# Second phase of a transformer layer: integer product scaled on ScalarE and GpSimd instead of VectorE, and statistics of two tiles ahead of both aggregations

### What is the reference?

```
qkv = x @ Wqkv + bqkv;  q_l, k_l = means of 32 tokens of q, k
attn1, attn2, attn3 = softmax(q k_l'), softmax(q_l k_l'), softmax(q_l k')
out = attn1 @ (pinv(attn2, 6 iterations) @ (attn3 @ v)) @ Wout + bout
x = layernorm(x + out)                                   # YB, X1
lhs_scale = max|x| of the row / 127                      # SQ
acc = int8(round(x / lhs_scale)) @ int8(rhs / rhs_scale) # EB
z = x + acc * lhs_scale * rhs_scale                      # ZB; rhs_scale is RSC
return layernorm(z)
```

### What was edited?

ScalarE takes the integer product from PSUM with the row's scale. GpSimd multiplies it by the column scales, and then adds X1 as before. On VectorE the two statistics of the second layernorm stand together, and their aggregations follow the first tile's YB; the first layernorm makes YB of both tiles, then both statistics, then one settling copy and both aggregations.

```diff
@@ -114,8 +114,8 @@
 WORK_BANK = {s: n % 2 for n, s in enumerate(RING)}
 WORK_LAST = {s: RING[n - 2] if n >= 2 else None for n, s in enumerate(RING)}
 
-DVE_BATCH, DVE_LOOP = 132, 12
-POOL_BATCH, POOL_LOOP = 96, 12
+DVE_BATCH, DVE_LOOP = 116, 10
+POOL_BATCH, POOL_LOOP = 112, 14
 CONSTANTS = 14
 
 
@@ -430,6 +430,7 @@
                 def residual(i, s):
                     t = b * TILES + i * 2 + s
                     pool.wait_ge(z_read, t + 1)
+                    link(nc.gpsimd.tensor_tensor(ZB[:, s, :], ZB[:, s, :], RSC[:], ALU.mult))
                     nc.gpsimd.tensor_tensor(ZB[:, s, :], ZB[:, s, :], X1[:, s, :], ALU.add).then_inc(z_sum, 1)
 
                 def step(i, new, mid, old):
@@ -863,6 +864,14 @@
 
 
                 def step(i, new, mid, old):
+                    def scaled(s):
+                        t = b * TILES + (i - 2) * 2 + s
+                        act.wait_ge(f_ready, t + 1)
+                        if not (isinstance(i, int) and i == 2):
+                            act.wait_ge(stored[s], (b * DUOS + i - 2) * 16)
+                        nc.scalar.activation(ZB[:, s, :], EB[s][:], ACT.Identity, scale=SQ[:, s:s + 1]
+                                             ).then_inc(z_read, 1)
+
                     def quantised(s):
                         act.wait_ge(ft_ready, b * TILES + (i - 2) * 2 + s + 1)
                         act.wait_ge(f_ready, b * TILES + (i - 2) * 2)
@@ -911,11 +920,15 @@
                     if old:
                         quantised(0)
                         quantised(1)
+                    if old:
+                        scaled(0)
                     if new and i is not FIRST:
                         exps(i, 0)
                     if mid:
                         attended(0)
                         attended(1)
+                    if old:
+                        scaled(1)
                     if new and i is not FIRST:
                         exps(i, 1)
                     if new and i is not LAST:
@@ -1144,34 +1157,35 @@
                                                 OH[:, 2 * half:2 * half + 2, :].bitcast(F32), sub
                                                 ).then_inc(d_lo, 1)
 
-                    def scaled(s):
-                        t = b * TILES + (i - 2) * 2 + s
-                        dve.wait_ge(f_ready, t + 1)
-                        if not (isinstance(i, int) and i == 2):
-                            dve.wait_ge(stored[s], (b * DUOS + i - 2) * 16)
-                        nc.vector.scalar_tensor_tensor(ZB[:, s, :], EB[s][:], SQ[:, s:s + 1], RSC[:],
-                                                       ALU.mult, ALU.mult).then_inc(z_read, 1)
-
                     def second_stats(s):
                         dve.wait_ge(z_sum, b * TILES + (i - 2) * 2 + s + 1)
-                        link(nc.vector.bn_stats(STAT[:, 2 + s, :], ZB[:, s, :]))
-                        settle_dve()
-                        nc.vector.bn_aggr(MV[:, 2 + s, :], STAT[:, 2 + s, :]).then_inc(z_stat, 1)
-
-                    def first_stats(s):
+                        return nc.vector.bn_stats(STAT[:, 2 + s, :], ZB[:, s, :])
+
+                    def second_moments():
+                        for s in range(2):
+                            nc.vector.bn_aggr(MV[:, 2 + s, :], STAT[:, 2 + s, :]).then_inc(z_stat, 1)
+
+                    def first_sum(s):
                         t = b * TILES + (i - 1) * 2 + s
                         dve.wait_ge(e_ready, t + 1)
                         dve.wait_ge(xr_bias, t + 1)
                         if i is not SECOND:
                             dve.wait_ge(ft_ready, t - 1)
                         nc.vector.tensor_tensor(YB[:, s, :], EB[s][:], XR[:, s, :], ALU.add).then_inc(y_read, 1)
-                        dve.wait_ge(y_read, t + 1)
-                        link(nc.vector.bn_stats(STAT[:, s, :], YB[:, s, :]))
+
+                    def first_stats():
+                        for s in range(2):
+                            dve.wait_ge(y_read, b * TILES + (i - 1) * 2 + s + 1)
+                            last_stats = nc.vector.bn_stats(STAT[:, s, :], YB[:, s, :])
+                        link(last_stats)
                         settle_dve()
-                        nc.vector.bn_aggr(MV[:, s, :], STAT[:, s, :]).then_inc(y_stat, 1)
+                        for s in range(2):
+                            nc.vector.bn_aggr(MV[:, s, :], STAT[:, s, :]).then_inc(y_stat, 1)
 
                     def scales(s):
                         dve.wait_ge(x1_done, b * TILES + (i - 1) * 2 + s + 1)
+                        if old:
+                            dve.wait_ge(z_read, b * TILES + (i - 2) * 2 + s + 1)
                         link(nc.vector.tensor_reduce(AMAX[:, s:s + 1], X1[:, s, :], X, ALU.max,
                                                      apply_absolute_value=True))
                         link(nc.vector.tensor_scalar(SQ[:, s:s + 1], AMAX[:, s:s + 1], 1e-12, 1.0 / 127.0,
@@ -1188,15 +1202,11 @@
                     if new and i is not FIRST:
                         shift(i, 0)
                         shift(i, 1)
-                    if old:
-                        scaled(0)
                     if new:
                         sums(0)
                     if mid:
                         attended(0)
                         attended(1)
-                    if old:
-                        scaled(1)
                     if new:
                         sums(1)
                         if i is not LAST:
@@ -1205,14 +1215,20 @@
                         x_lo(b + 1, 4)
                     if old:
                         second_stats(0)
-                        second_stats(1)
+                        link(second_stats(1))
+                        if not mid:
+                            settle_dve()
+                            second_moments()
                     if old and not mid and not last:
                         for t in range(5, AHEAD):
                             x_lo(b + 1, t)
                     ahead = mid and not new and not last
                     if mid:
-                        first_stats(0)
-                        first_stats(1)
+                        first_sum(0)
+                        if old:
+                            second_moments()
+                        first_sum(1)
+                        first_stats()
                     if ahead:
                         x_lo(b + 1, 0)
                     if i is LAST:
```

### Where does the old version spend its time?

One profiled execution on the slowest core, in us unless ns is written; L12 is line 12 of the kernel. 1 busy time (PEld: TensorE's weight loads), 2 busy tenths in 40 slices (PEclk: granted clock), 3 DMA queues, 4 the chain that ended last, 5 costly groups with the idle time before them and its releaser, 6 DMA issues.

```text
span 3736.3 us, 73514 instructions
## 1 busy us (share of the span) xinstructions
PE 3334.3 (89%) x26816; PEld 2887.8 (77%) x26816; DVE 2319.4 (62%) x4397; ACT 1567.8 (42%) x2861; POOL 868.1 (23%) x1451
## 2 busy tenths in 40 slices
PE   4999979999899997999989998899988999889997
PEld 3788867888678886888768887688876888778886
DVE  5436874478643786437863488634885448854587
ACT  2334543345333454334543345433454335533354
POOL 0003520035200352004510045100550005400055
PEclk9999999999899999999989999999999999999998
DMA  4001120011200112000120011200111001210011
GB/s 172 1 1 46 45 91 1 1 46 45 91 1 3 44 45 92 1 24 29 43 88 1 24 35 45 80 1 24 34 56 69 1 29 40 71 43 1 29 40 45
DMA packets 64048, 147.87 MB, mean 40 GB/s; under 512 B 8336, under 2 KB 8336, under 8 KB 59152
## 3 DMA queue, kind: packets, MB, share of 16 engines
q1 hardware_dynamic: 47632, 114.58, 9.2%
q10 hardware_dynamic: 16128, 29.37, 2.1%
HBM read 106.17 MB, written 37.75 MB: 39 GB/s over the span
## 4 chain that ended last, share of the span: by engine, by line
PE 64%; DVE 11%; issue 10%; ACT 7%; POOL 6%; DMA 1%; ACTq 1%; POOLq 0%; SPq 0%; DVEq 0%
PE WORK L470 7%; PE EB L625 7%; PE WORK L472 6%; PE WORK L471 6%; PE SBANK L470 5%; PE SBANK L471 5%; PE SBANK L472 5%; PE EB L603 3%; PE EB L604 3%; PE EB L664 3%; PE WORK L592 3%; PE EB L470 2%; PE EB L471 2%; PE EB L472 2%; DVE ETB L1104 1%
## 5 line engine op out<-in xcount | busy, mean ns | idle before, releaser
L284 POOL TENSOR_TENSOR TINY<-HALF 128x1 f32<-128x1 f32 x8 | 1.5, 193 | 1823.9 <-PE SBANK L472 1823.9
L1104 DVE TENSOR_TENSOR ETB<-WORK,ETB 128x512 fp32r<-128x512 f32 x256 | 176.5, 690 | 356.3 <-ACT ETB L844 356.3
L417 POOL TENSOR_TENSOR PR<-PR,SM 128x1024 f32<-128x1024 f32 x128 | 243.5, 1905 | 354.4 <-DVE SM L1138 345.3
L470 PE MATMUL SBANK<-XH,WQH 128*128 (+1 forms) x1024 | 304.3, 297 | 0.0
L472 PE MATMUL SBANK<-XH,WQL 128*128 (+1 forms) x1024 | 294.5, 288 | 0.0
L471 PE MATMUL SBANK<-XL,WQH 128*128 (+1 forms) x1024 | 294.5, 288 | 0.0
L433 POOL TENSOR_TENSOR ZB<-ZB,X 128x512 f32<-128x512 f32 x128 | 165.1, 1290 | 553.2 <-DVE ZB L1152 553.1
L1043 DVE SCALAR_TENSOR_TENSOR KTL<-WORK,BIAS,KTH 128x512 fp32r<-128x512 f32 x128 | 95.9, 749 | 315.7 <-ACT KTH L793 315.7
L603 PE MATMUL EB<-ETB,VH 128*128 128x256 f32 x1024 | 272.0, 299 | 0.0
L604 PE MATMUL EB<-ETB,VL 128*128 128x256 f32 x1024 | 254.7, 282 | 0.0
L835 ACT ACTIVATE E<-SBANK,NM 128x512 f32<-128x512 f32 x256 | 174.2, 689 | 148.6 <-DVE NM L1099 146.7
(11 more groups left out here) (180 smaller groups left out, 10149.4 us busy)
## 6 DMA issues: line engine op xcount, KB each, us to landing
E<-_attn_hidden_states_dram SPq DMA_DIRECT2D x128, 256.0 KB, 3.4
XR<-_attn_hidden_states_dram SPq DMA_DIRECT2D x128, 256.0 KB, 2.6
out_dram<-ZB ACTq DMA_DIRECT2D x112, 256.0 KB, 2.2
WSH<-wv_split SPq DMA_DIRECT2D x8, 1024.0 KB, 6.7
WSL<-wv_split SPq DMA_DIRECT2D x8, 1024.0 KB, 8.7
WSH<-wo_split SPq DMA_DIRECT2D x8, 1024.0 KB, 5.0
WSL<-wo_split SPq DMA_DIRECT2D x8, 1024.0 KB, 7.2
out_dram<-ZB SPq DMA_DIRECT2D x16, 256.0 KB, 2.7
```

What stands on the lines that cost most here:

```text
L417: nc.gpsimd.tensor_tensor(pr, pr, SM[:, s, :].rearrange("p (h a) -> p h a", a=1).to_broadcast([P, HEADS, LM]), ALU.mult).then_inc(b_norm, 1)
L470: nc.tensor.matmul(out_ap, lh, rh, start=start, stop=False)
L1104: nc.vector.tensor_tensor(ETB[:, c % 2, :, P:2 * P], w[:].rearrange("p (k m) -> p k m", k=4), ETB[:, c % 2, :, 0:P].bitcast(F32), sub).the ...
```

### What were the times without the change?

| what | value |
| --- | --- |
| median of 3 runs | 3735.78 us (3733.33 to 3736.57) |
| the profiled execution | span 3736.3 us |
| busy, whole span: PE, DVE, ACT, POOL | 89%, 62%, 42%, 23% |
| busy in a stretch of the second phase, 790 to 930 us: PE, DVE, ACT, POOL | 131.76, 123.97, 74.03, 74.48 us of 140 |
| granted TensorE clock there | 1.00 of full speed |
| start of the step's first QT on ScalarE, two steps in turn | 880.32 and 903.70 us |
| L433 on GpSimd, ZB+X, 128x512 | 1290 ns each, x128 |
| PE's waits from 790 to 930 us | 4.3 us for ACT's QT (6 times), 2.7 us for DVE's ATL (6), 0.5 us for DVE's QL (3), 0.4 us for DVE's OL (1) |

### Did it help?

Change in run time: +3.2%.

The median after the change is 3855.56 us (3853.0 to 3859.24, four runs), against 3734.56 us (3732.3 to 3736.57) for the kernel before beside it. The ratio is 1.0318, with a 95% interval of 1.0304 to 1.0333: about 121 us slower. Of the seven runs of the kernel before that stand beside the last two experiments, one took 5007.99 us at a mean granted clock of 0.60, where the others had 0.97; the ratios leave it out.

A forecast was written before the change was run, and what follows sets the result against it. The prediction took the chain letting TensorE begin the next step's similarities as the bound: 7 x 8 x 2.0 = 112 us, plus perhaps 5 us for draining and batch ends, gives 3852 us, range 3815 to 3882 us.

The forecast's parts named there:

- That chain, and its direction: Second phase: first tile's statistics stand behind second YB; RSTD near 898.1 instead of 896.13, next similarities 2.0 us later.
- 2.0 us in each of seven steps: Second phase: the delay before the next similarities, over seven steps of eight batches, costs 112 us.
- nothing later in the step gives time back: Rest of a second-phase step: TensorE has only its 0.16 us wait for QL, so the 2.0 us delay stays whole.
- its way to a faster kernel: VectorE's freed 1.5 us hides later statistics; TensorE's 0.16 and 0.51 us waits go, 32 us, giving 3704 us; faster: 0.05.
- perhaps 5 us: Draining step and longer GpSimd path at a batch's end: together add perhaps 5 us to the total.
- cost little: GpSimd's additional products start earlier and end before the first norm's statistics arrive, so they cost little.
- two settling copies saved in a step: VectorE, each step: two small settling copies removed along with two ZB products of 0.74 us; buys at most about 0.1 us.

The follow-up runs named there:

- the last two experiments: The change with the first layernorm's order undone, 3796.67 us; and the kernel before with only the first layernorm's order changed, 3855.35 us.

### Why was the prediction right in its total, and where two of its terms were not?

The main cause is the new order of the first layernorm on VectorE: both tiles' YB, then both statistics, then both aggregations. With that reordering alone, scaling and second layernorm as before, the kernel took 3855.35 us against 3741.25 us; with the whole change it took 3855.56 against 3734.56 us. The first tile's statistics had been made while TensorE still worked on the second tile's projection. Now they stand behind the second tile's YB, which waits for that projection, and GpSimd's RSTD, ScalarE's X, the row scale, QL and the next similarities on TensorE follow them in a chain. TensorE's wait for QL went from 0.16 to 2.00 us.

- That chain, and its direction, were forecast: the first tile's statistics were to stand behind the second tile's YB and hold up the next similarities. RSTD of the first tile was forecast about 2.0 us later; it starts 2.24 us after the second YB starts, where it was 0.26 us. The Trainium skill, "PSUM — Partial Sum Buffer", section "Engine vs sequencer instructions", says that the queues of ScalarE, VectorE and GpSimd are strictly first in, first out. The trace agrees: VectorE idles 1.20 us for the second projection while the first YB is ready and its statistics come later in the list.
- That this costs 2.0 us in each of seven steps, and that "nothing later in the step gives time back", was wrong. A steady step grew from 23.39 to 24.59 us, by 1.2 us. The wait for QL grew by 1.84 us, but a wait of 0.51 us for ATL before the transposes of the rounded YB went away. The forecast names this wait of 0.51 us in its way to a faster kernel, and leaves it out of its own sum. By the trace it went away because the distance from the first tile's X to the second's shrank from 2.08 to 1.43 us. Before, ScalarE started QH between them only when TensorE had just ended its query products (898.51 after 898.47 us); the late X finds them ready. The 56 distances between the starts of a batch's steps, seven in each of eight batches, grew by 66 us in all, not 112 us.
- That the draining step and the batch's end add "perhaps 5 us" was wrong by a factor of ten: they made 51.5 us (45.9 in the seven ways from a batch's last step to the next batch, 5.6 after the last), 6.6 us from each batch to the next. There no new pair's products cover a late tile, so TensorE's wait for the rounded YB of the last pair grew from 3.22 to 6.40 us. Of the 45.9 us between batches some 33 us are idle time of TensorE, and 12.5 us are longer busy time (1887.0 instead of 1874.5 us), as the granted clock stood at 0.50 for 229 instead of 166 us. With the orders of both layernorms changed and the scaling left on VectorE, it was 4.9 of the 6.6 us. With VectorE scaling in the two draining steps only, the changed kernel took 3829.77 us, so the longer way of the second layernorm has its part too. The trace shows ScalarE's scaling waiting 2.24 us for a store with the next batch's XH behind it, and VectorE's second statistics waiting 1.91 us for GpSimd with the next batch's XL behind them; which of the two counts was not tried.
- The two errors, 46 us too much and 47 us too little, cancelled by luck. The total came within 4 us of the forecast, but the split did not.
- That GpSimd's additional products "cost little" held for the steady step. The scaling moved alone took 3754.48 against 3739.36 us, 15 us more, and 3725.55 us when the column product was left out. So the product costs some 29 us, and the move without it gains 14 us. That the lighter VectorE brings this gain is not shown: in the profiled execution without the product TensorE's clock was higher (0.978 against 0.969 with it), and its busy time 23.7 us shorter. The product does not lengthen the steady step: it is 23.4 us in the kernel before, with the scaling moved, and with the product left out. The Trainium skill, "GPSIMD Engine Reference", section "4. When to use GPSIMD", has two-input elementwise operations about twice as slow on GpSimd as on VectorE; here the product took 1291 ns, and a like VectorE operation 690 ns.
- The forecast did not have the second layernorm's reordering as a cost. It is hidden under the larger one. With the first layernorm's order put back, the changed kernel still took 3796.67 us against 3741.25 us, with steps of 23.8 us: GpSimd begins its four RSTD groups with the second layernorm's two, these wait for aggregations that now stand behind the first YB, and the first layernorm's groups queue behind. Of these 55 us, 40 us lie between batches, so with the first layernorm's order put back most of the loss there stays. So the parts do not add up: 3855 us for one order alone, 3856 us for both, 3856 us for both with the move. That these three agree so closely is partly chance. With one or both orders changed and the scaling left on VectorE, the 56 step distances took 15 to 18 us more than with the whole change (1370.3 and 1368.0 against 1352.6 us), with the clock at 0.50 for 76 instead of 37 us, and the ways between batches took 8 to 12 us less. The second layernorm's order was not changed by itself.
- The forecast counted two settling copies saved in a step. The changed step has one where the kernel before has four, so three are saved; at about 0.1 us each this changes nothing above.
- The forecast's way to 3704 us, a lighter VectorE that hides the later statistics behind TensorE's work, did not come: VectorE was 122 us less busy, and the time went into its waits for the projection and for X.

### What carries over to other kernels?

Before an operation is placed later in an engine's list, look whether anything that it will stand behind waits for another engine, and who waits for its result. Here one settling copy saved was worth about 0.1 us (its row is 0.15 us long), and a first tile's result held behind the second tile's wait cost 2 us on the chain. Judge the drain of a software pipeline by itself: here the batches' ends carried over two fifths of the loss, since no work of a next step covered the delay there and TensorE's clock was lower for longer. Two delays that meet at one queue can hide each other, so each has to be undone alone and done alone before it is called harmless.

### What was not expected of the hardware?

With the added wait of 2 us TensorE's clock fell in some steps. In the kernel before, the stretch of steady steps from 790 to 930 us was granted a clock of 1.00 of full speed. After the change a stretch of steady steps, from 796 to 930 us, was granted 0.99. The windows of one such step, with columns for busy time of PE, PEld, DVE, ACT and POOL, then the granted TensorE clock, DMA share and GB/s:

```profile
894.00:896.00 2.00, 0.80 (x8) 0.56 (x6) 1.06 (x4) 1.98 (x4) 1.81 (x4) 1.00 0.44 163
896.00:898.00 2.00, 1.19 (x9) 1.19 (x10) 1.93 (x6) 2.00 (x5) 1.57 (x2) 0.93 0.27 99
898.00:900.00 2.00, 2.00 (x11) 2.00 (x11) 1.81 (x4) 1.71 (x4) 0.00 (x0) 0.50 0.00 0
900.00:902.00 2.00, 1.67 (x10) 1.12 (x10) 1.86 (x3) 1.26 (x2) 0.00 (x0) 0.71 0.00 0
902.00:904.00 2.00, 2.00 (x20) 2.00 (x19) 1.57 (x2) 1.73 (x2) 1.14 (x1) 1.00 0.00 0
```

After an idle stretch of 2.01 us before 896.81 the clock stood at 0.50, the lower of its two levels (1.2 of 2.4 GHz), for some 3 us, and matmuls of 128x256 took 0.41 instead of 0.28 us. The fall came 0.9 us after TensorE had started again. That step lasted 25.2 instead of 24.6 us. Each of the eight batches of the changed kernel has one step of 25.2 to 25.4 us, and in each of these steps the clock stood at 0.50 for 3.4 us, which makes some 5 us in all. The steps beside the one shown, with the same wait, kept a clock of 1.00. The Trainium skill, "TensorE: Matmul & The Clock Gate", section "Part 1: The HAM clock gate", says that the gate goes by how busy the array has recently been, and lists two states, 1.2 and 2.4 GHz; every clock record of this trace stands at 0.50 or 1.00 of full speed, which agrees. Which of the waits trips it was not tried.

The clock took more at the batches' ends, where TensorE waits longer: 229 us at 0.50 in the seven ways between batches, against 166 us before.
